# A gated cross-attention and ternary FFN block on 8 cores: mask added on VectorE, residual turned by VectorE blocks, new load and engine orders

### What is the reference?

```python
def attn(h, mem, mask):                         # h (32,100,512), mem (32,361,512), mask (32,361)
    s = einsum('bsd,bmd->bsm', h, mem) / sqrt(512)
    s = where(mask[:, None, :], s, -1e30)
    out = einsum('bsm,bmd->bsd', softmax(s), mem)
    return where(any(mask, -1)[:, None, None], out, 0)
def tern(w):                                    # w1, w3 (1365,512), w2 (512,1365)
    s = mean(abs(w)); return clip(round(w / s), -1, 1) * s
def ffn(x):
    h1, h3 = x @ tern(w1).T, x @ tern(w3).T
    return (silu(h1) * h3) @ tern(w2).T
x = x + tanh(g_xattn[0]) * attn(layernorm(x), ctx, mask)
x = x + tanh(g_ffn[0]) * ffn(layernorm(x))
```

### What does the change do?

The mask, which a matmul of a row of ones with a bias row put into the scores' bank, is loaded spread over 100 partitions, turned into a bias by GpSimd, and added by VectorE in the instruction that takes the maximum; the sum goes to `prob`, and the exponential reads it from there. The residual no longer goes through TensorE and ScalarE: VectorE transposes it in 32x32 blocks (`turn`), and 16 transfers inside SBUF put the blocks in their places. There are four early chunks of w1 instead of three, and `up` goes through the hi parts of a chunk before the lo parts. The w1 pieces are loaded ahead of the last contexts, all sums of w1 are ScalarE's, and every engine has a new order. The last two output pieces are cut at token 300 instead of 272, and the last third of each natural context loads 112 partitions instead of 128.

```diff
 LOAD_STEPS = [
-    ("x", 0), ("cn", 0, 0), ("cn", 0, 1), ("cn", 0, 2), ("x", 1), ("cT", 1), ("x", 2), ("cn", 1), ("cn", 2), ("x", 3),
-    ("cT", 3), ("cn", 3), ("w1", 0), ("w1", 1), ("w1", 2), ("w1", 3), ("w1", 4), ("w3", 0), ("w3", 1), ("w3", 2),
-    ("w3", 3),
+    ("x", 0), ("cn", 0, 0), ("cn", 0, 1), ("x", 1), ("cn", 0, 2), ("x", 2), ("mask", 0), ("cT", 1), ("cn", 2), ("w1", 3),
+    ("cT", 3), ("w1", 4), ("x", 3), ("w1", 2), ("w1", 1), ("cn", 1), ("w1", 0), ("cn", 3), ("w3", 0), ("w3", 1),
+    ("w3", 2), ("w3", 3),
 ]
 PE_STEPS = [
-    ("fill", 10, 1), ("mask", 0), ("gates", 0), ("mask", 1), ("x1T", 0), ("cTT", 0), ("cTT", 1), ("fill", 4, 1),
-    ("cTT", 2), ("scores", 0, 0, 2, 0, 256), ("scores", 0, 2, 4, 0, 256), ("fill", 6, 1), ("x1T", 1),
-    ("scores", 0, 0, 4, 256, 361), ("scores", 1, 0, 3), ("scores", 1, 3, 4), ("PT", 0), ("mask", 2), ("x1T", 2),
-    ("readout", 0, 0, 2), ("readout", 0, 2, 3), ("cTT", 3), ("PT", 1), ("cTT", 4), ("mask", 3), ("cTT", 5),
-    ("readout", 1, 0, 3), ("x1T", 3), ("scores", 2, 0, 4), ("scores", 3, 0, 1), ("x2T", 0), ("scores", 3, 1, 4),
-    ("PT", 2), ("resT", 0), ("x2T", 1), ("readout", 2, 0, 3), ("PT", 3), ("resT", 1), ("readout", 3, 0, 3), ("total", 0),
-    ("x2T", 2), ("resT", 2), ("up1_early", 0), ("up1_early", 1), ("x2T", 3), ("resT", 3), ("up1_early", 2),
+    ("fill", 19, 1), ("cTT", 0), ("gates", 0), ("x1T", 0), ("cTT", 1), ("fill", 1, 1), ("fill", 2, 1),
+    ("scores", 0, 0, 4, 0, 128), ("cTT", 2), ("scores", 0, 0, 4, 128, 256), ("x1T", 1), ("scores", 0, 0, 4, 256, 361),
+    ("x1T", 2), ("scores", 1, 0, 3), ("PT", 0), ("scores", 1, 3, 4), ("cTT", 3), ("cTT", 4), ("cTT", 5),
+    ("readout", 0, 0, 2), ("scores", 2, 0, 4), ("PT", 1), ("x1T", 3), ("readout", 0, 2, 3), ("scores", 3, 0, 1),
+    ("scores", 3, 1, 4), ("PT", 2), ("readout", 1, 0, 3), ("x2T", 0), ("PT", 3), ("readout", 2, 0, 3), ("x2T", 1),
+    ("total", 0), ("readout", 3, 0, 3), ("x2T", 2), ("up1_early", 0), ("up1_early", 1), ("up1_early", 2), ("x2T", 3),
+    ("up1_early", 3),
 ]
 DVE_STEPS = [
-    ("stats1", 0), ("stats1", 1), ("max", 0), ("stats1", 2), ("alpha", 0), ("max", 1), ("res", 0), ("stats1", 3),
-    ("stats2", 0), ("alpha", 1), ("norm2", 0), ("res", 1), ("max", 2), ("stats2", 1), ("alpha", 2), ("x2lo", 0),
-    ("norm2", 1), ("max", 3), ("sum", 0), ("x2lo", 1), ("sum", 2), ("res", 2), ("stats2", 2), ("alpha", 3), ("sum", 7),
-    ("norm2", 2), ("mean", 0), ("res", 3), ("x2lo", 2), ("clip", 0), ("stats2", 3), ("clip", 1), ("clip", 2),
-    ("norm2", 3), ("sum", 8), ("x2lo", 3), ("half", 0), ("clip", 3),
+    ("stats1", 0), ("stats1", 1), ("stats1", 2), ("max", 0), ("max", 1), ("stats1", 3), ("alpha", 0), ("max", 2),
+    ("res", 0), ("stats2", 0), ("norm2", 0), ("alpha", 1), ("max", 3), ("res", 1), ("stats2", 1), ("x2lo", 0),
+    ("alpha", 2), ("norm2", 1), ("res", 2), ("stats2", 2), ("mean", 0), ("x2lo", 1), ("norm2", 2), ("alpha", 3),
+    ("clip", 0), ("res", 3), ("clip", 1), ("x2lo", 2), ("stats2", 3), ("clip", 2), ("norm2", 3), ("clip", 3), ("sum", 8),
+    ("x2lo", 3), ("half", 0),
 ]
 ACT_STEPS = [
-    ("tanh", 0), ("cTT", 0), ("x1T", 0), ("cTT", 1), ("cTT", 2), ("x1T", 1), ("exp", 0), ("PT", 0), ("x1T", 2),
-    ("exp", 1), ("PT", 1), ("cTT", 3), ("cTT", 4), ("cTT", 5), ("x1T", 3), ("exp", 2), ("x2T", 0), ("PT", 2), ("resT", 0),
-    ("x2T", 1), ("exp", 3), ("sum", 1), ("sum", 5), ("PT", 3), ("sum", 6), ("sum", 4), ("sum", 3), ("resT", 1),
-    ("x2T", 2), ("round", 0), ("round", 1), ("round", 2), ("resT", 2), ("x2T", 3), ("round", 3), ("resT", 3),
+    ("cTT", 0), ("x1T", 0), ("tanh", 0), ("cTT", 1), ("cTT", 2), ("x1T", 1), ("exp", 0), ("x1T", 2), ("PT", 0),
+    ("cTT", 3), ("cTT", 4), ("exp", 1), ("cTT", 5), ("sum", 7), ("x1T", 3), ("sum", 6), ("exp", 2), ("PT", 1), ("sum", 4),
+    ("sum", 3), ("PT", 2), ("sum", 5), ("exp", 3), ("x2T", 0), ("PT", 3), ("sum", 0), ("sum", 1), ("sum", 2), ("x2T", 1),
+    ("round", 0), ("round", 1), ("x2T", 2), ("round", 2), ("round", 3), ("x2T", 3),
 ]
 POOL_STEPS = [
-    ("bias", 0), ("bias", 1), ("rs1", 0), ("rs1", 1), ("gate", 0), ("bias", 2), ("bias", 3), ("rs1", 2), ("rs2", 0),
-    ("rs1", 3), ("gate", 1), ("gate", 2), ("rs2", 1), ("gate", 3), ("rs2", 2), ("rs2", 3),
+    ("rs1", 0), ("bias", 0), ("bias", 1), ("rs1", 1), ("bias", 2), ("bias", 3), ("gate", 0), ("rs1", 2), ("gate", 1),
+    ("rs1", 3), ("gate", 2), ("rs2", 0), ("gate", 3), ("rs2", 1), ("rs2", 2), ("rs2", 3),
 ]
 
-W1_SUMS = ((0, 2, "dve"), (2, 4, "act"), (4, 5, "dve"), (5, 7, "act"), (7, 8, "act"), (8, 9, "act"), (9, 10, "act"), (10, 11, "dve"))
+W1_SUMS = ((0, 2, "act"), (2, 4, "act"), (4, 5, "act"), (5, 7, "act"), (7, 8, "act"), (8, 9, "act"), (9, 10, "act"), (10, 11, "act"))
...
 ACT_BESIDE_U1 = {
-    2: [("sum", 13), ("round", 4)], 4: [("sum", 12), ("sum", 11)], 5: [("round", 5)], 7: [("round", 6)],
-    8: [("sum", 17), ("round", 7)], 9: [("sum", 15)], 10: [("round", 8)],
+    1: [("round", 4), ("sum", 13), ("sum", 11), ("sum", 12), ("round", 5)], 5: [("round", 6)], 7: [("round", 7)],
+    8: [("sum", 15), ("round", 8), ("sum", 17)],
 }
 ACT_BESIDE_U3 = {
-    1: [("round", 9)], 5: [("round", 10)], 7: [("round", 11), ("round", 12)], 10: [("round", 13)],
+    0: [("round", 9)], 3: [("round", 10)], 5: [("round", 11), ("round", 12)], 7: [("round", 13)],
 }
 DVE_BESIDE_U1 = {
-    1: [("sum", 10)], 2: [("clip", 4)], 4: [("sum", 9), ("clip", 5), ("mean", 1)],
-    6: [("sum", 19), ("clip", 6), ("sum", 18)], 8: [("sum", 14), ("clip", 7), ("sum", 16)], 10: [("clip", 8)],
+    0: [("clip", 4)], 1: [("sum", 9), ("sum", 10), ("clip", 5)], 3: [("mean", 1), ("turn", 0)],
+    5: [("clip", 6), ("sum", 18)], 7: [("sum", 14)], 8: [("clip", 7), ("sum", 16), ("sum", 19), ("turn", 1)],
+    9: [("turn", 2)], 10: [("clip", 8)],
 }
 DVE_BESIDE_U3 = {
-    2: [("clip", 9)], 6: [("mean", 2), ("clip", 10)], 8: [("clip", 11)], 10: [("clip", 12), ("clip", 13)],
+    0: [("turn", 3)], 3: [("clip", 9)], 4: [("mean", 2)], 5: [("clip", 10)], 9: [("clip", 11)],
+    10: [("clip", 12), ("clip", 13)],
 }
 
...
-    OUT_PIECES = [(d, 0, NT) for d in range(DC - 1)] + [(DC - 1, 0, NT - P), (DC - 1, NT - P, NT)]
+    OUT_PIECES = [(d, 0, BC) for d in range(DC - 1)] + [(DC - 1, 0, BC - 1), (DC - 1, BC - 1, BC)]
+    BLOCK = 32
+    ROWS, COLS = -(-S // BLOCK), P // BLOCK
...
-    x1 = [sb(f"x1_{k}", [S, D]) for k in range(BC)]
-    resT = sb("resT", [P, DC, NT])
+    x1_region = sb("x1_region", [P, BC * D])
+    x1 = [x1_region[:, k * D:(k + 1) * D] for k in range(BC)]
+    turned = sb("turned", [P, COLS, DC, BC, BLOCK])
+    resT = sb("resT", [P, DC, BC, ROWS * BLOCK])
...
-                    first, end = (part[0] * D, (part[0] + 1) * D) if part else (0, MC * D)
-                    sp.dma_start(ctx_n_region[:, k * MC * D + first:k * MC * D + end], ctx_n[k][:, first:end])\
-                        .then_inc(cn_loaded[k][part[0] if part else 0], 16)
+                    spans = [(part[0], part[0] + 1)] if part else [(0, MC - 1), (MC - 1, MC)]
+                    for a, b in spans:
+                        own, cols = slice(0, P if b < MC else TAIL), slice(k * MC * D + a * D, k * MC * D + b * D)
+                        sp.dma_start(ctx_n_region[own, cols], ctx_n[k][own, a * D:b * D])\
+                            .then_inc(cn_loaded[k][part[0] if part else 0], 16)
+                elif name == "mask":
+                    sp.dma_start(mask_in[:, :], mask[0:1, :].partition_broadcast(S)).then_inc(mask_loaded, 16)
...
                 load_w(2, p)
+            sp.wait_ge(turned_ready, BC)
+            for a in range(ROWS):
+                wide_row = min(BLOCK, S - a * BLOCK)
+                for q in range(COLS):
+                    own = slice(q * BLOCK, (q + 1) * BLOCK)
+                    sp.dma_start(resT[own, :, :, a * BLOCK:a * BLOCK + wide_row],
+                                 turned[a * BLOCK:(a + 1) * BLOCK, q, :, :, 0:wide_row]).then_inc(placed, 16)
...
-            act.dma_start(mask_in[:, :], mask).then_inc(mask_loaded, 16)
...
-                    act.activation(prob[k % 2][:, 0:M], score_bank[k % 2][0:S, 0:M], ACT.Exp, bias=nmax[k][:, :], scale=rs1[k][:, :],
+                    act.activation(prob[k % 2][:, 0:M], prob[k % 2][:, 0:M], ACT.Exp, bias=nmax[k][:, :], scale=rs1[k][:, :],
                                    accum_out=rsum[k][:, :]).then_inc(prob_ready, 1)
...
                 elif name == "max":
+                    dve.wait_ge(bias_ready, k + 1)
                     dve.wait_ge(scores_ready, k + 1)
-                    dve.tensor_reduce(smax[k][:, :], score_bank[k % 2][0:S, 0:M], AX.X, ALU.max).then_inc(smax_ready, 1)
+                    dve.tensor_tensor_reduce(prob[k % 2][:, 0:M], score_bank[k % 2][0:S, 0:M], bias[:, k * M:(k + 1) * M],
+                                             1.0, NEG, ALU.add, ALU.max, smax[k][:, :]).then_inc(smax_ready, 1)
                     dve.wait_ge(smax_ready, k + 1)
...
+                elif name == "turn":
```

(115 more changed lines are left out.)

### What does the profiler show before the change?

How to read it: one execution, slowest core, us unless ns; L and a number is a source line. 1 busy time by engine, 2 the same in 40 slices (tenths; PEclk the granted TensorE clock), 3 DMA queues, 4 the chain that set the end, 5 groups by cost and what they waited for, 6 DMA issues and landing times.

```text
span 88.5 us, 1437 instructions; the slowest of 8 cores (86.6 to 88.5 us)
## 1 busy us (share of the span) xinstructions
PE 83.5 (94%) x502; PEld 53.1 (60%) x502; DVE 53.6 (61%) x120; ACT 49.7 (56%) x88; POOL 20.3 (23%) x43
## 2 busy tenths in 40 slices
PE   5999999999999999949999999999999999999980
PEld 4668887637456644435875566655655666665570
DVE  0230605907646997798878929999699935502350
ACT  3201704254321599876699999997769599300000
POOL 6330022600241210203000000000589644700000
PEclk9999999999999999999999999999999999999999
DMA  1889999999999999999981000000000000001322
GB/s 22 242 206 292 290 346 327 288 375 356 327 314 317 328 315 337 290 340 355 337 295 56 0 0 0 0 0 0 7 0 0 0 0 0 0 7 48 135 94 93
DMA packets 4266, 14.92 MB, mean 169 GB/s; under 512 B 483, under 2 KB 1380, under 8 KB 3620
## 3 DMA queue, kind: packets, MB, share of 16 engines
q1 hardware_dynamic: 4256, 14.84, 51.8%
q10 hardware_dynamic: 4, 0.00, 0.0%
HBM read 14.02 MB, written 0.82 MB: 168 GB/s over the span
## 4 chain that ended last, share of the span: by engine, by line
PE 94%; DVE 2%; issue 1%; POOL 0%; POOLq 0%
PE Ub L717 30%; PE Ub L740 13%; PE Ub L591 7%; PE Rb L632 6%; PE Ub L604 6%; PE Ub L632 6%; PE Ub L646 6%; PE Sb L646 6%; PE Rb L717 5%; PE Sb L740 4%; PE Ub L687 4%; DVE x L540 1%; PE Sb L664 1%; PE Ub L664 1%; DVE x2lo L552 1%
## 5 line engine op out<-in xcount | busy, mean ns | idle before, releaser
L717 PE MATMUL Ub<-x2hi,wq 128*128 128x400 f16 (+3 forms) x88 | 25.5, 310 | 1.3 <-DVE x2lo L552 1.2
L717 PE MATMUL Ub<-x2lo,wq 128*128 128x400 f16 (+3 forms) x88 | 25.5, 310 | 0.0
L379 POOL TENSOR_TENSOR w_region<-gf,w_region 128x400 f16<-128x400 f32 (+1 forms) x11 | 10.4, 970 | 25.1 <-ACT w_region L459 25.1
L717 PEld LDWEIGHTS Ub<-x2hi,wq 128*128 128x128 f16 (+1 forms) x88 | 8.8, 101 | 6.3 <-DVE x2lo L552 1.5
L740 PE MATMUL Ub<-w_region,w_raw 128*128 128x400 f16 (+5 forms) x88 | 12.2, 291 | 0.0
L717 PEld LDWEIGHTS Ub<-x2lo,wq 128*128 128x128 f16 (+1 forms) x88 | 8.7, 100 | 4.5
L740 PEld LDWEIGHTS Ub<-w_region,w_raw 128*128 128x128 f16 (+1 forms) x88 | 8.2, 98 | 4.4
L591 PE MATMUL Ub<-shares 128*128 128x256 f16 x32 | 6.7, 391 | 1.0 <-POOL shares L334 1.0
L469 DVE BATCH_NORM_STATS2 bn<-x_in 100x6 f32<-100x512 f32 x4 | 2.8, 689 | 7.8 <-DMA x_in<-x 7.8
L459 ACT ACTIVATE w_region<-gf 128x400 f16<-128x400 f32 (+1 forms) x11 | 5.5, 529 | 2.9 <-DVE gf L577 2.9
L514 DVE TENSOR_SCALAR wq<-q_ring 128x1536 f16<-128x1536 int16 (+3 forms) x10 | 4.8, 480 | 3.5 <-ACT q_ring L407 3.2
(11 more groups left out here) (89 smaller groups left out, 134.8 us busy)
## 6 DMA issues: line engine op xcount, KB each, us to landing
ctx_n_region<-ctx_n SPq DMA_DIRECT2D x3, 768.0 KB, 12.3
w_raw<-w SPq DMA_DIRECT2D x2, 1024.0 KB, 24.3
ctx_t_region<-w SPq DMA_DIRECT2D x2, 1024.0 KB, 14.2
ctx_t_region<-ctx_t SPq DMA_DIRECT2D x2, 722.0 KB, 11.1
w_region<-w SPq DMA_DIRECT2D x1, 1280.0 KB, 18.6
x_in<-x SPq DMA_DIRECT2D x4, 224.0 KB, 7.8
ctx_n_region<-ctx_n SPq DMA_DIRECT2D x3, 256.0 KB, 5.7
w_region<-w SPq DMA_DIRECT2D x1, 768.0 KB, 21.3
```

The lines of the kernel that those rows point to most:

```text
L379: pool.tensor_tensor(glo[own, c, :], gf[c % HRING][own, :], ghi[own, c, :], ALU.subtract).then_inc(glo_ready, 1)
L717: last = pe.matmul(Ub[pos % NU][0:cols, first:end], wq[n][:, at:at + cols], part[:, d, first:end], start=d == 0 and part is x2hi, stop=d = ...
```

### What were the times without the change?

| | us |
|---|---|
| median of 3 runs | 90.62 (90.60 to 90.66) |
| the profiled execution, its own time | 90.57 |
| its span, first to last instruction, slowest core | 88.5 |
| spans of the eight cores | 86.6 to 88.5 |
| TensorE busy | 83.5 (94%) |
| VectorE / ScalarE / GpSimd busy | 53.6 / 49.7 / 20.3 |

### What was predicted before the run?

The prediction took TensorE, busy 83.5 of 88.5 us, to set the end. Savings of 1.15 us (start's loss counted), 0.6 us of waiting and 0.3 us behind the first w1 chunk made about 2.05 us: 88.6 us, range 87.5 to 90.0.

### What happened to the run time?

The edit cost 3.2% of the run time.

The changed kernel takes 93.48 us (median of 4 runs, 93.29 to 93.72) against 90.64 us for the kernel before in the same comparison: the ratio is 1.032, with a 95% interval of 1.027 to 1.036. It is slower by 2.8 us, where 2.0 us less were forecast.

The account below looks back on a forecast made before the run.

Parts of the forecast that it names:

- The order of loads should not stall TensorE: Load queue: at the rate seen, the second context lands by about 23 us and its readout comes near 27.
- The start of the first w1 chunk: First w1 chunk on TensorE: starts near 38.0 us, after 1.15 us less work and 0.6 us less waiting.
- the start, where 0.1 us was to be lost: Kernel start: 31 fills end near 7.9 us, two masks and ten later fills go out; 0.1 us lost.
- 1.86 us were to go: Before the first w1 chunk: two masks (0.28 us each), two residual turns (about 0.35 each) and 0.6 of waiting go.
- The smaller wait: First w1 chunk: its 1.23 us wait for x2lo shrinks by 0.6 us, as it needs only x2hi.
- Behind the first chunk, 0.3 us were to be gained: After first w1 chunk: last residual turn saves 0.35 us, fourth split chunk costs about 0.1, shorter last piece gains a little.
- The way to slower that was named: Kernel end: 16 residual transfers, at 2.0 us each in series, end near 88 us, kernel near 94.5; slower overall 0.13.
- the sum: Whole kernel: TensorE savings before and behind the first w1 chunk total about 2.05 us, giving 88.6 us.
- the 1.9 us at the front: Before the first w1 chunk: masks and turns save 1.15 us with the start's loss counted, the shorter wait 0.6.

### Why was the prediction wrong?

**The main cause: the mask's transfer, which the prediction did not price.** The change replaces a transfer of 1.4 KB by one of 141 KB that reads the same 1,444 bytes of HBM for each of 100 partitions, and queues it ahead of the transposed context that the second row's scores need. While it runs, one core of each neighbouring pair moves 141 to 190 GB/s where the other moves 247 to 341. That context lands late, TensorE waits 3.5 to 4.5 us for it, and then works at a granted clock of 0.50 for another 2.5 us of loss. With the mask laid out in one row per partition and nothing else altered, the packets and bytes being the same, the kernel took 89.39 instead of 93.48 us: 4.1 us, which is more than the whole loss of 2.8. With the transfer left out altogether it took 89.32 us.

**"The order of loads should not stall TensorE"** was the step that failed. It took the rate seen in the kernel before for all that stands in the queue, gave the new mask transfer no price, and had a time only for the second row's natural context: landed by about 23 us, its readout near 27. The transposed context, which that row's scores need ten microseconds earlier, was the one that came late. The figure of 23 us was too early as well: even with the mask cured the readout waited for the natural context until 27.09 us on the slowest core, for 0.86 us, and with no spread mask transfer at all seven cores of eight waited there for 0.2 to 1.1 us. The fourth row's x, loaded later than before, landed near 20.5 us and cost TensorE another 0.79 us on that slowest core. So the order of loads stalls TensorE by itself, by 1.65 us there, beside the 4.1 us of the mask's transfer.

**The start of the first w1 chunk, forecast near 38.0 us instead of 39.70.** On the late cores it came at 40.30 to 42.23 us. With the mask cured it was 37.82 us on the slowest core, near the forecast, but by luck. The forecast read one core of the kernel before, which had been the latest by more than 1 us, and the rows show why: until about 10 us its matmuls took nearly twice as long as on its neighbour, though the granted clock of both is given as 1.00. The same eight transposes on that core and on core 1:

```profile
7.59 1.92 PE L687 MATMUL Ub<-ident,ctx_n_region 128*128 128x128 f32 x8
6.39 1.06 PE L687 MATMUL Ub<-ident,ctx_n_region 128*128 128x128 f32 x8
```

The kernel before starts with 22 fill matmuls, the changed one with 31; behind them, in the changed kernel and with the mask cured, four such transposes took 0.60 to 0.66 us on every core. In 19 further executions the kernel before took 89.5 to 89.6 us in 7, with no core's span above 87.6 us, and 90.6 to 90.8 us in 12, with one to three cores at 88.5 to 88.8 us. The longer row of fills may be what keeps a core from running slow there, but no run changed the fills alone, and the prediction did not have this gain. So the start, where 0.1 us was to be lost, gave the slowest core 1.24 us (the second row's scores began at 12.76 instead of 14.00 us), while over the cores the median of this start went from 12.2 to 12.9 us. From there to the first w1 chunk 1.86 us were to go, and 0.64 us went on the slowest core (25.70 to 25.06 us), which now had the two waits of 0.86 and 0.79 us for late loads. Without them it would have been 2.3 us, an estimate from these rows, so the masks, the turns and the shorter wait were not sized too high, but new waits took most of it back. The median start of the first w1 chunk went from 37.94 to 37.30 us. The smaller wait was right: ScalarE's x2hi held the chunk for 0.60 us where x2lo had held it for 1.23.

**Behind the first chunk, 0.3 us were to be gained.** This step failed too, and on every core alike: from the first w1 to the first w2 chunk it took 31.24 us before and 31.99 us after, 0.75 us longer. The prediction counted what TensorE no longer does and left VectorE out, though VectorE was 8.1 to 8.8 of 10 us busy there already. Four turns of 0.70 us in that stretch brought it to 9.5 and 9.9 of 10 us on the slowest core, the products of the w3 chunks came late, and TensorE waited 1.0 us for them ahead of w2. With the turns left out and the mask cured the wait was gone, the stretch took 30.82 us, 0.4 us less than before, and the kernel 88.49 us against 89.66. So the gain on TensorE was there, close to the forecast 0.3, and the turns gave it back with more. A kernel that needs the residual has to turn it somewhere.

**The way to slower that was named did not occur.** It gave 94.5 us, near the measured time, but by another mechanism: the 16 transfers that place the residual ending too late. They were issued in 10.6 us, 0.62 us each, a 64 KB one landed 2.3 us after its issue, and on the slowest core the last was issued at 77.3 us, while the first sum that reads them started at 83.4 us, held by TensorE. The nearness of the two times is chance.

**What it adds up to.** Mask cured and turns left out, the kernel took 88.49 us beside the forecast of 88.6. That does not confirm the sum. Its last 0.3 us were right for TensorE (from the first w1 chunk to the end 48.5 instead of 48.8 us), but most of the 1.9 us at the front came from a late core that was not late this time. With the mask cured and the turns in, the kernel took 89.39 us, about as much as the kernel before in the executions without a late core (89.5 us).

The Trainium skill, HBM Reference, section Specifications (TRN2), states that the two cores of a domain share its bandwidth. This case shows more than a sharing: from 8 to 12 us core 1 moved 164 GB/s with the repeated row and 302 with own rows, while its neighbour gained far less, 319 against 299, so the two together lost 118 GB/s. Which part of the memory the repeated reads hold up, and why it is one core of a pair, is not shown by any run. The Trainium skill, DMA: Bandwidth & Descriptors, section Why a DMA increments its semaphore by 16 and not by 1, states that a transfer over 100 partitions runs on 10 engines. The repeated row over 112 partitions took 91.35 us instead of 93.48, which agrees with a cost of that kind, but own rows over 100 partitions removed the whole of it (89.39 us), so it is the second factor, not the first.

### What carries over to other kernels?

When a change moves work off the engine that sets the end, price what takes its place in its own queue, at the moment it runs there: a load at the head of a saturated queue delays all that stands behind it, and a busy VectorE passes its delay on. A load that spreads one short row over the partitions should read a row per partition, laid out beforehand; standing where nothing urgent is behind it may do as well, which was not tried. With eight cores, compare the spans of all of them first, before and after: here a split within pairs went with a repeated read of memory, and a sum that starts from the one late core counts its lateness as work.

### What did the hardware show that was not expected?

- A repeated read of one 1,444-byte row, 100 times on each of eight cores, cut the rate of one core of each pair to 141 to 190 GB/s for some 4 us, with its DMA engines busy 52 to 83% of the time; with the same bytes read from 100 rows each core moved 273 to 345 GB/s.
- After 4.5 us of idle TensorE (core 1) the granted clock was 0.50 for the first 5 us of work; with 32 fills (3.7 us) in the gap it stayed at 1.0, and the eight matmuls behind it took 2.8 instead of 5.3 us.
- On one core of the kernel before, the matmuls took nearly twice their time until about 10 us (eight transposes 1.92 us against 1.06 on its neighbour), while its granted clock was given as 1.00.
- A VectorE transpose in 32x32 blocks of 128x512 fp32 took 0.70 us, and a 64 KB transfer inside SBUF in pieces of 128 bytes landed in 2.3 us.
